# Layer 0 mixing: reciprocals on VectorE replaced by a logarithm and an exponential on ScalarE with a Newton step

**Trace summary.** One profiled execution on the slowest core, in us unless ns is written; L12 is line 12 of the kernel. 1 busy time (PEld: TensorE's weight loads), 2 busy tenths in 40 slices (PEclk: granted clock), 3 DMA queues, 4 the chain that ended last, 5 costly groups with the idle time before them and its releaser, 6 DMA issues. The chain is left out here.

```text
span 3397.7 us, 46461 instructions
## 1 busy us (share of the span) xinstructions
PE 3025.7 (89%) x14629; PEld 1833.1 (54%) x14629; DVE 2115.2 (62%) x6568; ACT 1397.8 (41%) x3126; POOL 1391.7 (41%) x981
## 2 busy tenths in 40 slices
PE   7869995999599997999999999689999668999998
PEld 4447773666355554555555545465666445555554
DVE  4659998996444524566666654522223477888886
ACT  4435664544266661344444433122332333334331
POOL 1437000556154541122222211143005599999992
PEclk9889997999799998999999997799999879999998
DMA  5667543332300001000000000312222200000000
GB/s 180 238 227 233 164 150 106 113 115 80 131 1 1 1 1 44 7 20 1 19 20 19 19 13 13 134 65 83 88 86 89 86 0 7 7 7 7 7 7 13
DMA packets 138188, 221.08 MB, mean 65 GB/s; under 512 B 12896, under 2 KB 106336, under 8 KB 137184
## 3 DMA queue, kind: packets, MB, share of 16 engines
q1 hardware_dynamic: 99136, 146.92, 13.1%
q0 software_dynamic: 18432, 50.36, 4.7%
q10 hardware_dynamic: 20384, 20.84, 1.8%
HBM read 107.45 MB, written 110.62 MB: 64 GB/s over the span
## 5 line engine op out<-in xcount | busy, mean ns | idle before, releaser
L2322 DVE CUSTOM_DVE_ANT_0 a_ps_s<-a_ps_s,a_hide_row,a_fmax 128x384 f32<-128x384 f32 (+3 forms) x512 | 248.7, 554 | 111.5 <-PE a_ps_s L2026 111.5
L3615 POOL TENSOR_TENSOR c_prod<-c_q,c_k 128x2048 f32<-128x2048 f32 x64 | 287.0, 4510 | 36.5 <-DVE c_y L3675 22.4
L3615 POOL TENSOR_TENSOR c_prod<-c_att,c_v 128x2048 f32<-128x2048 f32 x64 | 286.8, 4507 | 17.8 <-DVE c_y L3675 17.8
L2234 POOL TENSOR_SCALAR_AFFINE_SELECT a_probs<-a_probs 128x512 f32<-128x512 f32 x128 | 79.9, 636 | 478.1 <-ACT a_probs L2511 478.1
L1527 POOL TENSOR_TENSOR a_probs<-a_probs,a_causal 128x512 f32<-128x512 f32 (+1 forms) x96 | 157.6, 1651 | 203.1 <-ACT a_probs L1756 203.1
L1756 ACT ACTIVATE a_probs<-a_ps_s 128x512 f32<-128x512 f32 (+1 forms) x384 | 171.1, 536 | 112.1 <-PE a_ps_s L1396 112.1
L3449 PE MATMUL c_side<-c_w_e,c_h2T 128*128 128x512 f32 x448 | 213.2, 634 | 0.8 <-DVEq L3822 0.8
L2511 ACT ACTIVATE a_probs<-a_ps_s 128x512 f32<-128x512 f32 (+1 forms) x384 | 171.6, 534 | 74.4 <-PE a_ps_s L2048 73.5
L709 PE MATMUL p_side<-pe_w_expert,p_sortedT 128*128 x636 | 176.5, 401 | 0.0
L2899 POOL DMA_INDIRECT b_rows<-y_scratch,b_slot_int x64 | 63.2, 987 | 239.4 <-issue 239.4
L3675 DVE TENSOR_REDUCE c_att<-c_prod 128x128 f32<-128x2048 f32 x64 | 143.5, 2278 | 22.6 <-POOL c_prod L3615 22.4
(11 more groups left out here) (508 smaller groups left out, 7267.6 us busy)
## 6 DMA issues: line engine op xcount, KB each, us to landing
p_sorted_in<-sorted_scratch SPq DMA_DIRECT2D x39, 512.0 KB, 5.0
y_scratch<-p_y_out SPq DMA_DIRECT2D x39, 512.0 KB
sorted_scratch<-all_zero ACTq DMA_DIRECT2D x1, 12160.0 KB, 60.4
sorted_scratch<-all_zero SPq DMA_DIRECT2D x1, 9088.0 KB, 30.0
b_sorted_in<-sorted_scratch SPq DMA_DIRECT2D x17, 512.0 KB, 4.6
y_scratch<-b_y_out SPq DMA_DIRECT2D x17, 512.0 KB, 3.2
sorted_scratch<-all_zero ACTq DMA_DIRECT2D x1, 8192.0 KB, 38.0
all_x_res<-x SPq DMA_DIRECT2D x8, 512.0 KB, 5.4
```

Of the source, the lines that this page charges most:

```text
L2322: last = nc.vector.tensor_tensor_reduce(out=there, in0=there, in1=hide_row[:, (TT - 1 - t) * P:], scale=HD ** -0.5, scalar=fmax[i % 2][:, ...
L3615: nc.gpsimd.tensor_tensor(out, left[:, heads].broadcast_to([P, HALF, HEADS, HD]), right.broadcast_to([P, HALF, HEADS, HD]), ALU.mult).then ...
```

**Old kernel.**

| what | value |
|---|---|
| median of three runs | 3397.12 us |
| the profiled execution's own time | 3399.43 us |
| span of its profile | 3397.7 us |
| TensorE busy over the span | 3025.7 us (89%) |
| VectorE busy over the span | 2115.2 us (62%) |
| ScalarE busy over the span | 1397.8 us (41%) |
| 680 to 700 us: TensorE, VectorE, ScalarE busy | 20.00, 19.70, 4.47 us |
| 700 to 720 us: TensorE, VectorE, ScalarE busy | 18.33, 19.71, 12.75 us |

**Task.**

```python
def step(carry, kv_t):                       # _wkv, a scan over the tokens
    aa, bb, pp = carry
    kk, vv = kv_t
    uu_kk = u + kk
    p = jnp.maximum(pp, uu_kk)
    e1 = jnp.exp(pp - p)
    e2 = jnp.exp(uu_kk - p)
    y = (e1 * aa + e2 * vv) / (e1 * bb + e2)
    ...
y = _wkv(time_decay, time_first, k, v)
x = x + jax.nn.sigmoid(r) * y
h2 = _ln(x, ln2_g, ln2_b)
h2s = _shift(h2, time_shift)
kk = jnp.square(jax.nn.relu(h2s @ Wck))
kv = kk @ Wcv
rr = jax.nn.sigmoid(h2s @ Wcr)
x = x + rr * kv
```

**Modification.** ScalarE no longer adds 1 or the bonus to q with an Identity. It takes a logarithm of 1e-8 times the sum, with the addend given as the bias, and after that an exponential of the negated logarithm, which gives a rough reciprocal. VectorE makes one Newton step from it in two passes: (q + addend) times the rough value, then that less 2, times the rough value, which is the reciprocal with its sign turned; a factor of -1 in two later operations turns it back. The reciprocals on VectorE are gone. `near_inv` and `near_den` are new tiles, and the constants of the logarithm are set up once.

```diff
--- before.py
+++ after.py
@@ -12,6 +12,7 @@
 
 
 
+import math
 from contextlib import ExitStack
 
 import concourse.bass as bass
@@ -883,6 +884,7 @@
 def layer0_mix(nc, io, keep):
 
 
+    SMALL = 1e-8
     FF = 4 * D
     NF = FF // P
     with ExitStack() as stack:
@@ -893,12 +895,15 @@
         w_cr = room.sb("w_cr", KD, D)
         cols = room.sb("cols", KD, 4)
         bonus = room.sb("bonus", KD)
-        ones = room.sb("ones", 1)
+        small_bonus = room.sb("small_bonus", KD)
+        small, log_small = room.sb("small", 1), room.sb("log_small", 1)
         v_sb = room.sb("v_sb", KD, T)
         r_sb = room.sb("r_sb", KD, T)
         xn = room.sb("xn", TT, D)
         inv = room.sb("inv", KD, T)
         den = room.sb("den", KD, T)
+        near_inv = room.sb("near_inv", KD, T)
+        near_den = room.sb("near_den", KD, T)
         total = room.sb("total", KD, T + 1)
         y = room.sb("y", KD, T)
         x1 = room.sb("x1", TT, D)
@@ -911,14 +916,15 @@
         ln = LayerNorm(nc, room, "ln", keep)
         weights_in, cols_in, setup_done = room.sem("weights_in"), room.sem("cols_in"), room.sem("setup_done")
         v_in, r_in, xn_in = room.sem("v_in"), room.sem("r_in"), room.sem("xn_in")
-        q_read, chain, y_ready = room.sem("q_read"), room.sem("chain"), room.sem("y_ready")
+        logs_ready, rough_ready = room.sem("logs_ready"), room.sem("rough_ready")
+        chain, y_ready = room.sem("chain"), room.sem("y_ready")
         x1_ready, x1_added = room.sem("x1_ready"), room.sem("x1_added")
         shift_step, shift_ready, hn_ready = room.sem("shift_step"), room.sem("shift_ready"), room.sem("hn_ready")
         kk_ready, rr_ready = room.sem("kk_ready"), room.sem("rr_ready")
         batch_done = room.sem("batch_done")
         gathered = keep.gathered0
         part_combined, combined = room.sem("part_combined"), room.sem("combined")
-        CHAIN = 6
+        CHAIN = 8
         block = room.block()
 
         def own_rows(i, n, t):
@@ -1064,24 +1070,40 @@
             dve.wait_ge(cols_in, ONE + DMA)
             nc.vector.tensor_copy(hT[:, :, 0:1], cols[:, :, 2:3]).then_inc(setup_done, 1)
             nc.vector.memset(total[:, :, 0:1], 0.0).then_inc(setup_done, 1)
-            nc.vector.memset(ones[:], 1.0).then_inc(setup_done, 1)
+            nc.vector.memset(small[:], SMALL).then_inc(setup_done, 1)
+            nc.vector.memset(log_small[:], math.log(SMALL)).then_inc(setup_done, 1)
 
             def values(i):
-                dve.wait_ge(q_read, ONE + 2 * i + 1)
+                at = CHAIN * i
+                dve.wait_ge(rough_ready, ONE + 2 * i + 1)
+                for k in range(KD):
+                    last = nc.vector.scalar_tensor_tensor(out=near_inv[:, k, :], in0=q_at(i, k, 0), scalar=1.0,
+                                                          in1=inv[:, k, :], op0=ALU.add, op1=ALU.mult)
+                last.then_inc(chain, 1)
+                dve.wait_ge(rough_ready, ONE + 2 * i + 2)
+                for k in range(KD):
+                    last = nc.vector.scalar_tensor_tensor(out=near_den[:, k, :], in0=q_at(i, k, 0),
+                                                          scalar=bonus[:, k:k + 1], in1=den[:, k, :],
+                                                          op0=ALU.add, op1=ALU.mult)
+                last.then_inc(chain, 1)
+                dve.wait_ge(chain, ONE + at + 1)
+                nc.vector.scalar_tensor_tensor(out=near_inv[:], in0=near_inv[:], scalar=-2.0, in1=inv[:],
+                                               op0=ALU.add, op1=ALU.mult).then_inc(chain, 1)
+                dve.wait_ge(chain, ONE + at + 2)
+                nc.vector.scalar_tensor_tensor(out=near_den[:], in0=near_den[:], scalar=-2.0, in1=den[:],
+                                               op0=ALU.add, op1=ALU.mult).then_inc(chain, 1)
+                dve.wait_ge(chain, ONE + at + 3)
+                for k in range(KD):
+                    last = nc.vector.scalar_tensor_tensor(out=near_inv[:, k, :], in0=near_inv[:, k, :], scalar=-1.0,
+                                                          in1=q_at(i, k, 1), op0=ALU.mult, op1=ALU.mult)
+                last.then_inc(chain, 1)
+                dve.wait_ge(chain, ONE + at + 5)
                 dve.wait_ge(v_in, ONE + DMA * (i + 1))
-                nc.vector.reciprocal(inv[:], inv[:]).then_inc(chain, 1)
-                dve.wait_ge(chain, ONE + CHAIN * i + 1)
                 for k in range(KD):
-                    last = nc.vector.tensor_tensor(inv[:, k, :], inv[:, k, :], q_at(i, k, 1), ALU.mult)
-                last.then_inc(chain, 1)
-                dve.wait_ge(q_read, ONE + 2 * i + 2)
-                nc.vector.reciprocal(den[:], den[:]).then_inc(chain, 1)
-                dve.wait_ge(chain, ONE + CHAIN * i + 2)
-                for k in range(KD):
-                    last = nc.vector.tensor_tensor_scan(total[:, k, 1:T + 1], v_sb[:, k, :], inv[:, k, :], 0.0,
+                    last = nc.vector.tensor_tensor_scan(total[:, k, 1:T + 1], v_sb[:, k, :], near_inv[:, k, :], 0.0,
                                                         ALU.add, ALU.mult)
                 last.then_inc(chain, 1)
-                dve.wait_ge(chain, ONE + CHAIN * i + 4)
+                dve.wait_ge(chain, ONE + at + 6)
                 if i:
                     for half in range(2):
                         dve.wait_ge(*side.when_filled("y", i - 1, half))
@@ -1089,9 +1111,10 @@
                     last = nc.vector.scalar_tensor_tensor(out=y[:, k, :], in0=v_sb[:, k, :], scalar=bonus[:, k:k + 1],
                                                           in1=total[:, k, 0:T], op0=ALU.mult, op1=ALU.add)
                 last.then_inc(chain, 1)
-                dve.wait_ge(chain, ONE + CHAIN * i + 5)
-                nc.vector.tensor_tensor(y[:], y[:], den[:], ALU.mult).then_inc(chain, 1)
-                dve.wait_ge(chain, ONE + CHAIN * i + 6)
+                dve.wait_ge(chain, ONE + at + 7)
+                nc.vector.scalar_tensor_tensor(out=y[:], in0=y[:], scalar=-1.0, in1=near_den[:],
+                                               op0=ALU.mult, op1=ALU.mult).then_inc(chain, 1)
+                dve.wait_ge(chain, ONE + at + 8)
                 dve.wait_ge(r_in, ONE + DMA * (i + 1))
                 nc.vector.tensor_tensor(y[:], y[:], r_sb[:], ALU.mult).then_inc(y_ready, 1)
 
@@ -1140,7 +1163,7 @@
                             in1=x_res[:, tile, :], op0=ALU.mult, op1=ALU.add)
                     last.then_inc(part_combined if n < TOP0 - 1 else combined, 1)
 
-            dve.wait_ge(setup_done, ONE + 4)
+            dve.wait_ge(setup_done, ONE + 6)
             values(0)
             new_rows(0)
             measure(0)
@@ -1161,16 +1184,21 @@
         @block.scalar
         def _(act):
             act.wait_ge(cols_in, ONE + DMA)
+            act.wait_ge(setup_done, ONE + 4)
             nc.scalar.activation(bonus[:], cols[:, :, 3], ACT.Exp).then_inc(setup_done, 1)
-            act.wait_ge(setup_done, ONE + 4)
+            nc.scalar.activation(small_bonus[:], cols[:, :, 3], ACT.Exp, bias=log_small[:, 0:1]).then_inc(setup_done, 1)
+            act.wait_ge(setup_done, ONE + 6)
 
             def read_q(i):
                 act.wait_ge(y_ready, ONE + i)
-                for out, shift in ((inv, ones[:, 0:1]), (den, None)):
+                for out, shift in ((inv, None), (den, small_bonus)):
                     for k in range(KD):
-                        last = nc.scalar.activation(out[:, k, :], q_at(i, k, 0), ACT.Identity,
-                                                    bias=bonus[:, k:k + 1] if shift is None else shift)
-                    last.then_inc(q_read, 1)
+                        last = nc.scalar.activation(out[:, k, :], q_at(i, k, 0), ACT.Ln, scale=SMALL,
+                                                    bias=small[:, 0:1] if shift is None else shift[:, k:k + 1])
+                    last.then_inc(logs_ready, 1)
+                for n, out in enumerate((inv, den)):
+                    act.wait_ge(logs_ready, ONE + 2 * i + n + 1)
+                    nc.scalar.activation(out[:], out[:], ACT.Exp, scale=-1.0, bias=log_small[:, 0:1]).then_inc(rough_ready, 1)
 
             def rows_normalised(i):
                 act.wait_ge(shift_ready, ONE + i + 1)
```

**Predicted.** The prediction took ScalarE's middle stretch, not VectorE's total, as the bound: 17 us of waits in batches 1 to 5, some 3 us for the start and batch 0, 8 us of slower products; +28 us, 3425 us, range 3408 to 3440.

**Outcome.** New time over old: 1.0098, so slower.

The changed kernel takes 3430.74 us (median, 3423.66 to 3433.03), the kernel before in the same comparison 3396.52 us: a ratio of 1.0098, 95% interval 1.008 to 1.0115, or 34 us slower. The span of the profiled execution goes from 3397.7 to 3428.9 us. The loss lies in the mixing stage: the first transfer of layer 1 starts at 906.36 us in place of 875.65 us. Of these 30.7 us, 1.2 us are a later entry into the stage.

The account below looks back on a forecast made before the run.

Parts of the forecast that it names:

- ScalarE's price: Reading of q, mixing stage: logarithms cost what the Identity did; two exponentials, two table loads and waits end it 5.1 us later.
- The wait that remains: Reading of q, batches 1 to 5: 1.7 us of slack absorb part of 5.1 us; 3.4 us remain each, 17 us.
- The clock: Down products on TensorE run slower after a longer gap: 1.7 us in each of five batches, 8 us.
- The start: Start of the mixing stage and batch 0: some 3 us added.
- VectorE's side: Mixing stage: reciprocals replaced by shorter passes save VectorE some 50 us in all, almost none of it on the path.
- the step that TensorE has only that gap to give back: Middle of the mixing stage: TensorE's only regular gap is 1.68 us ahead of the down products, ended by ScalarE's squares.
- The strongest other way: Mixing stage: VectorE paces, ScalarE's additions fit its idle time, six gaps of 1.7 us close; 3387 us, faster given 0.05.

**Why the prediction was right in direction and size, and which steps missed.**

**Main cause.** ScalarE's reading of q in the mixing stage stands between the first and second half of the squares, and TensorE's down products wait for all squares. The change lengthens the reading from 4.35 to 9.07 us, so TensorE stands idle longer in batches 1 to 5 and then runs the products at a lower clock. With ScalarE's added work alone, and VectorE left as it was, the kernel took 3427.8 us, against 3430.7 us with the whole change and 3396.5 us without. In batches 1 to 5 of the changed kernel ScalarE goes from the exponentials to the normalised rows without a wait for GpSimd, so there it is ScalarE's own work that TensorE waits for.

**ScalarE's price.** The prediction took the logarithms to cost what the Identity did, and two table loads of 1.28 us, two exponentials and small waits to add 5.1 us; the trace shows 4.72 us, with the two loads at 1.28 us and the exponentials at 1.15 and 1.13 us. The Trainium skill, in "ScalarE: Activation LUTs", section "Table sets: the hidden batching unit", says that a logarithm followed by an exponential needs one load, as a set holds both. The trace disagrees: the eight readings show eight loads ahead of the logarithms and eight ahead of the exponentials. With the loads alone added to the kernel before, it took 3409.3 us, against 3398.1 us without.

**The wait that remains.** The forecast was 3.4 us in each of batches 1 to 5, 17 us. The idle time of TensorE ahead of the turned rows and the down products in those batches went from 7.5 us in all to 22.9 us, 15.4 us more. The size was right. The place was only half right: the forecast put one gap of about 5 us ahead of the down products, and the trace splits it into some 1.67 us ahead of the turned rows and 2.91 us ahead of the products.

**The clock.** The forecast was 1.7 us for the products of each of five batches, 8 us, from one slow row of the kernel before. The products took 15.51, 16.36, 16.78, 17.00 and 17.11 us in place of 14.08 us, 12.4 us more in all, while batch 6 won 1.7 us back. So this term was too small: the loss was not one fixed amount for each gap, but grew from batch to batch, with a granted clock of 0.91 at first and 0.82 at the last. What sets its size stays open: with the table loads alone the products of one batch ran at full speed after 2.90 us of idle time and those of the next took 15.73 us after 2.89 us, and with ScalarE's additions alone the fifth batch fell back from 17.13 to 15.54 us. With TensorE kept busy in its waits by unused products the down products went back to 14.08 us and the kernel to 3417.0 us, 13.7 us less than with the change as it is.

**The start.** The forecast of 3 us for the start of the stage and batch 0 came out: the first down products begin 4.35 us later, of which 1.24 us are the later entry, so 3.1 us remain. The prediction gave no working for it, so the agreement shows no step of it to be right.

**VectorE's side.** The prediction said that VectorE's saving of some 50 us would bring almost nothing because TensorE has so little idle time to give back. In the middle of the stage the bound holds: with ScalarE's reading as short as before, with the rough value zero so that the first part of layer 0 adds nothing to the rows, and VectorE's passes started after GpSimd, the gaps of batches 2 to 5 shrank only from 1.67 to 0.85 us. That kernel took 3387.7 us, 9.5 us below the kernel before. But the step that TensorE has only that gap to give back left out the start of the stage, where TensorE's first work waits for VectorE: there the first down products began 7.7 us earlier. The prediction also missed a second cost. The same kernel without that one wait took 3428.0 us: the new passes then hold up GpSimd's small operations of the layer norm, one of them for 5.11 us in place of 0.20 us, and the normalised rows wait for it. The reciprocals that ran at this place before did not do that (the same operation took 0.2 us beside them). In the changed kernel the hold-up hardly shows, since ScalarE's longer reading makes VectorE start late; the longest hold, 5.13 us, lay under the down products of batch 0 and delayed nothing on TensorE, and at the start of the stage two operations took 0.77 and 0.84 us in place of 0.20 us, for which ScalarE waited 1.00 us. That this cost stayed hidden was luck for the forecast, which did not know of it. The two costs lie side by side and do not add, and taking away either alone saves almost nothing: 3428.0 us without ScalarE's price, 3427.8 us with the reciprocals in place of VectorE's passes.

**The rule that names it.** The Trainium skill, in "SBUF — State Buffer", section "SBUF: two separate sides", says that VectorE and GpSimd share a pair of ports as an exclusive lock, which a VectorE operation with two inputs from SBUF holds against a GpSimd operation that reads SBUF. The trace agrees in kind: the 5.11 us lie under passes with two inputs, and the reciprocal with one input showed none. It goes further than one instruction, as the hold lasted over the passes that followed one another without a break, from 682.13 to 687.24 us. The run with the wait shows that the overlap with VectorE's passes is the cost; that the port is the reason was not tested by itself, and why the two GpSimd operations just before came through sooner, in 1.67 and 1.00 us, stays open.

**The strongest other way.** It supposed VectorE to be the pacer and ScalarE's additions to fit into idle time, for 3387 us. ScalarE's additions alone refute that, at 3427.8 us. The 3387.7 us of the kernel with the short reading and the wait come near its number by another way: the gaps did not close, and most of the gain lies at the start of the stage.

**The sum.** The start gives 4.35 us, the idle time 15.4, the clock 12.4 less 1.7, and batch 6's gap, down from 2.10 to 1.27 us, takes 0.8 away: 29.6 us. About one microsecond of the 30.7 us in the stage is not assigned to a row, and some 3 us lie between the medians' difference and that of the two profiled executions. The forecast of 28 us came near partly because the wait, put 1.6 us too high, and the clock, put some 2.7 us too low, err in opposite directions.

**What to carry to other kernels.**

Before work is moved from a full engine to an idle one, look at what stands next in the idle engine's program order and which engine waits for that: the busy share of 41% said nothing about the 9 us in which ScalarE was the one everything waited for. When a change has two parts, run each alone before naming the cause, as two costs that lie side by side hide each other. A chain of VectorE operations with two SBUF inputs was not free for GpSimd here: one wait that placed it after the small GpSimd operations that others wait for saved 40 us.

**What the runs showed of the hardware that was not expected.**

A GpSimd operation on 128x4 stretched with VectorE's passes. These are the groups by line over the mixing stage, first of the kernel before:

```profile
L1043 POOL TENSOR_TENSOR p_neg_mean<-all_zero,p_neg_mean 128x4 f32<-128x4 f32 x8 | 1.8, 229 | 0.6
```

and of the kernel with VectorE's new passes and the short reading:

```profile
L1049 POOL TENSOR_TENSOR p_neg_mean<-all_zero,p_neg_mean 128x4 f32<-128x4 f32 x8 | 23.9, 2984 | 0.6
```

The mean goes from 229 to 2984 ns over the eight batches, with the same data size; four of the eight took 5.08 to 5.13 us. And with idle time of about 4.6 us in two parts ahead of them in every batch, the same 64 products took 15.5 us in batch 1 and 17.1 us in batch 5, at a granted clock that is a mean of its two levels of 1.2 and 2.4 GHz; 1.02 and 2.74 us of unused products in the two parts of the gap brought 14.08 us back.
